# Second edge stage of a two-layer graph network: scores at step 2, half of the masks a group ahead, one-hots first on ScalarE, gathers written out, unread matmuls

**Profiler page.** The page is one execution under the profiler, slowest core; times in us unless marked ns, Lnnn a source line. Parts: engine busy times, 40 slices in busy tenths (PEclk is TensorE's granted clock), DMA queues, the critical chain, the costliest instruction groups (busy, mean ns, idle before and its releaser), DMA issues. The chain is left out here.

```text
span 1622.9 us, 30324 instructions
## 1 busy us (share of the span) xinstructions
PE 1363.6 (84%) x6912; PEld 955.8 (59%) x6913; DVE 1125.8 (69%) x2052; ACT 870.4 (54%) x2145; POOL 796.3 (49%) x809
## 2 busy tenths in 40 slices
PE   6979999999999999859999999946777777777761
PEld 2456767676767777634666788834544555455541
DVE  5369999999999999863444422226777777777767
ACT  2367777777777777711221222256655556556622
POOL 2046666666666666610000100047777777777723
PEclk9989999999999999989999999967898888897966
DMA  4257676767676767764000144333333333333541
GB/s 160 98 143 199 189 201 188 196 188 196 189 189 194 195 191 196 170 199 158 1 1 0 54 144 151 134 117 98 101 97 94 99 97 100 97 100 94 94 42 63
DMA packets 156727, 211.73 MB, mean 130 GB/s; under 512 B 65476, under 2 KB 116872, under 8 KB 156168
## 3 DMA queue, kind: packets, MB, share of 16 engines
q0 software_dynamic: 45056, 139.90, 32.1%
q1 hardware_dynamic: 108216, 64.97, 13.8%
q10 hardware_dynamic: 3408, 6.29, 1.1%
HBM read 181.66 MB, written 29.43 MB: 130 GB/s over the span
## 5 line engine op out<-in xcount | busy, mean ns | idle before, releaser
L640 POOL DMA_INDIRECT G<-A_table,ixr x352 | 392.1, 1114 | 202.4 <-DVE hb L682 95.7
L1236 POOL DMA_INDIRECT G<-L_table,ixr x352 | 355.2, 1009 | 125.0 <-issue 90.9
L1502 PE MATMUL pw<-G,ohf 128*128 128x264 f32 x704 | 270.6, 492 | 82.7 <-DVE G L1277 81.0
L778 PE MATMUL pz<-w1e,ep 128*128 128x512 f32 x704 | 235.1, 415 | 8.5 <-DVE G L674 7.8
L674 DVE TENSOR_TENSOR G<-pz,G 128x1024 f32<-128x1024 f32 x176 | 215.0, 1221 | 30.0 <-PE pz L780 16.5
L780 PE MATMUL pz<-B,ohT 128*128 x704 | 220.0, 394 | 0.0
L1502 PEld LDWEIGHTS pw<-G,ohf 128*128 128x128 f32 x704 | 131.9, 227 | 128.9 <-issue 60.1
L792 PE MATMUL pp<-hb,oh 128*128 128x512 f32 x616 | 174.1, 404 | 32.0 <-DVE hb L682 32.0
L682 DVE SCALAR_TENSOR_TENSOR hb<-G,hb 128x1024 fp32r<-128x1024 f32 x154 | 188.0, 1221 | 2.0
L737 ACT ACTIVATE hb<-G 128x1024 fp32r<-128x1024 f32 x154 | 161.2, 1047 | 2.6 <-DVE G L674 2.6
L792 PEld LDWEIGHTS pp<-hb,oh 128*128 128x128 f32 x616 | 110.1, 188 | 81.4 <-DVE hb L682 40.4
(11 more groups left out here) (214 smaller groups left out, 1980.3 us busy)
## 6 DMA issues: line engine op xcount, KB each, us to landing
ef<-in_efT SPq DMA_DIRECT2D x178, 128.0 KB, 3.3
L_table<-row SPq DMA_DIRECT2D x20, 1056.0 KB, 4.6
G<-A_table,ixr POOLq DMA_INDIRECT x352, 4.0
G<-L_table,ixr POOLq DMA_INDIRECT x352, 2.8
A_table<-Ab ACTq DMA_DIRECT2D x20, 256.0 KB, 2.0
meta_b<-in_meta SPq DMA_DIRECT2D x184, 4.0 KB
xTs<-in_xT SPq DMA_DIRECT2D x1, 2560.0 KB, 10.0
xs<-in_x SPq DMA_DIRECT2D x1, 2560.0 KB, 19.3
```

The costliest lines, as they stand in the source:

```text
L640: pool.indirect_dma_start(G[:, j % GR, :], None, A_dram, bass.IndirectOffsetOnAxis(ap=ixr[:, j:j + 1], axis=0)).then_inc(g_in[j % GR], 16)
L778: mm(z, ep[:, j // CE % 2, j % CE * P:(j % CE + 1) * P], m.w1e[:, w, :], start=(w == 0), stop=False)
L1236: pool.indirect_dma_start(G[:, b, j, :], None, T_dram, bass.IndirectOffsetOnAxis(ap=ixr[:, b, j:j + 1], axis=0)).then_inc(g_in[b][j], 16)
L1502: last = mm(pw[:, j // 2 % 2, 0:ROW], ohf[:, 1 - b, j, :], G[:, 1 - b, j, :], start=(j % 2 == 0), stop=(j % 2 == 1))
```

**Starting point.**

| what | value |
|---|---|
| time, median of 3 (lowest, highest) | 1621.46 us (1617.84, 1625.14) |
| the profiled execution's own time | 1624.7 us |
| its span | 1622.9 us |
| PE busy | 1363.6 us (84%) |
| DVE busy | 1125.8 us (69%) |
| ACT busy | 870.4 us (54%) |
| POOL busy | 796.3 us (49%) |

**Task.**

```python
N, E = 2500, 40000          # nodes of 256 features, edges; 8 edge types, 8 heads of 32
# layer 0
h = relu(concat(x[src], x[dst], edge_attr) @ W1 + b1)
aggregated = segment_sum(h @ W2 + b2, dst)
x = layernorm(x + x + relu(concat(x, aggregated) @ W3 + b3) @ W4 + b4)
# layer 1
h_all = einsum('nf,rof->rno', x, W).reshape(8, n, 8, 32)
h_src, h_dst = h_all[edge_type, src], h_all[edge_type, dst]
scores = einsum('ehd,hd->eh', h_src, attn_src) + einsum('ehd,hd->eh', h_dst, attn_dst)
scores = where(scores > 0, scores, 0.2 * scores)
amax = maximum(segment_max(scores, dst), 0.0)
w = exp(scores - amax[dst])
w = w / (segment_sum(w, dst) + 1e-12)[dst]
x = layernorm(x + segment_sum(h_src * w[..., None], dst).reshape(n, 256))
```

**Change tried.** The gathers of GpSimd are written out for all 22 groups, read their indices in place instead of from a copy, and wait for the sums of the messages once for two steps. `SCO` goes from 5 to 2; the weights' last subtraction moves from the end of the body to step 14. The masked target scores of the first half of group n+1 are formed in body n. On ScalarE the one-hots of the next group go first and the widened one-hots (`widen`) late, the spread of targets to the end of the body before. On TensorE the one-hots are turned two at a time, the target scores stand at steps 8 to 11, 14 and 15, and ahead of some messages `keep_busy` issues matmuls whose result is overwritten unread: 14 in a group. The register loads of the tile numbers halve, since two steps share a tile.

```diff
         with ExitStack() as ctx:
             G = sb(ctx, "G1", [P, 2, GU, ROW])
-            ixr = sb(ctx, "ixr1", [P, 2, GU], U32)
...
             set1 = sem(ctx, "set1")
+            EDGE = 14
+            TURNS = (2, 3, 4, 5, 7, 8, 9, 10)
+            SCORES = (8, 9, 10, 11)
+            FILL = {0: 4, 2: 2, 4: 2, 6: 2, 10: 1, 12: 2, 14: 1}
             CH = 2
-            SCO = 5
+            SCO = 2
...
             def load_tiles(eng, regs, gi):
-                eng.load(regs, m.nt_i[0:1, bass.ds(gi * GU, GU)])
+                eng.load(regs, m.nt_i[0:1, :].rearrange("o (k two) -> o k two", two=2)[:, bass.ds(gi * (GU // 2), GU // 2), 0])
...
                 def _(pool):
-                    def gather(n, b, u):
-
-                        first = isinstance(u, int) and u == 0
-                        if not first:
-                            for j in range(GU):
-                                pool.wait_ge(g_in[b][j], u * 16)
-                        pool.sem_inc(s["gate_1"], 1)
-                        pool.tensor_copy(ixr[:, b, :], m.tab_ix[:, bass.ds(n * GU, GU)]).then_inc(s["indices_copied"], 1)
-                        pool.wait_ge(s["indices_copied"], n + 1)
-                        pool.sem_inc(s["gate_1"], 1)
+                    for n in range(GROUPS):
                         for j in range(GU):
-                            if not first:
+                            t = n * GU + j
+                            if n >= 2 and j % 2 == 0:
                                 pool.wait_ge(s["summed"], (n - 2) * (GU // 2) + j // 2 + 1)
                                 pool.sem_inc(s["gate_1"], 1)
-                            pool.indirect_dma_start(G[:, b, j, :], None, T_dram,
-                                                    bass.IndirectOffsetOnAxis(ap=ixr[:, b, j:j + 1], axis=0)
-                                                    ).then_inc(g_in[b][j], 16)
-
-                    gather(0, 0, 0)
-                    gather(1, 1, 0)
-                    gather(2, 0, 1)
-                    with pool.Fori(1, GROUPS // 2 - 1) as i:
-                        gather(i * 2 + 1, 1, i)
-                        gather(i * 2 + 2, 0, i + 1)
-                    gather(GROUPS - 1, 1, GROUPS // 2 - 1)
+                            pool.indirect_dma_start(G[:, n % 2, j, :], None, T_dram,
+                                                    bass.IndirectOffsetOnAxis(ap=m.tab_ix[:, t:t + 1], axis=0)
+                                                    ).then_inc(g_in[n % 2][j], 16)
...
                     def body(n, b, u, prev, now, nxt):
-                        c = [3]
+                        c = [4] if not isinstance(n, int) or n >= 0 else [3 + K]
+                        group = n
 
                         def do(ins):
                             c[0] += 1
                             ins.then_inc(s["dve_steps"], 1)
-                            dve.wait_ge(s["dve_steps"], n * K + c[0])
+                            dve.wait_ge(s["dve_steps"], group * K + c[0])
...
                         def accumulate(j):
                             t = (n - 1) * (GU // 2) + j // 2
-                            nt = dve.snap(regs[j], min_val=0, max_val=NT - 1)
+                            nt = dve.snap(regs[j // 2], min_val=0, max_val=NT - 1)
...
-                        def target_scores(k):
...
+                        def edge_weights():
+
+                            dve.wait_ge(s["edge_max"], n + 1)
+                            do(dve.tensor_reduce(w8[:, 0, :], pm[:, 1:4, :].rearrange("p q n -> p n q"), AX.X, ALU.add))
+                            dve.tensor_tensor(w8[:, 0, :], sc[:, 0, :], w8[:, 0, :], ALU.subtract).then_inc(s["less_max"], 1)
...
                             dve.wait_ge(rounded, n + 1)
@@ -1352,13 +1346,19 @@
                             if prev and j == 0:
                                 largest_weight()
                                 messages(0)
+                            if now and j == 1:
+                                target_scores(n, 3)
+                            if nxt and j == 13:
+                                target_scores(n + 1, 2)
                             if prev and j % CH == CH - 1 and j + 1 < GU:
                                 messages((j + 1) // CH)
                             if prev and j and j % 2 == 0:
                                 accumulate(j - 2)
+                            if nxt and j == 12:
+                                target_scores(n + 1, 0)
                             if now:
-                                if 1 <= j <= 4:
-                                    target_scores((0, 2, 1, 3)[j - 1])
+                                if j == 0:
+                                    target_scores(n, 1)
                                 if j == SCO:
                                     scores()
                                 if j == SCO + 2:
@@ -1371,15 +1371,12 @@
                                     node_max()
                                 if j == SCO + 8:
                                     less_part(mxf[:, :, :], bw[:, :, :], mx[:, 0, :, :], s["node_max_0"], s["node_max_rest"])
+                                if j == EDGE:
+                                    edge_weights()
                                 if j == SCO + 9:
                                     less_part(mx[:, 2, :, :], mxf[:, :, :], mx[:, 1, :, :], s["node_max_1"], s["node_max_parts"])
                         if prev:
                             accumulate(GU - 2)
-                        if now:
-                            dve.wait_ge(s["edge_max"], n + 1)
-                            do(dve.tensor_reduce(w8[:, 0, :], pm[:, 1:4, :].rearrange("p q n -> p n q"), AX.X, ALU.add))
-                            dve.tensor_tensor(w8[:, 0, :], sc[:, 0, :], w8[:, 0, :], ALU.subtract).then_inc(s["less_max"], 1)
-                            assert c[0] == K + 3, c
 
...
                         def widen(k):
 
-                            act.wait_ge(s["one_hots"], n * 4 + k + 1)
                             wait_count(act, s["summed"], (n - 2) * (GU // 2) + 2 * k + 2)
                             nc.scalar.activation(ohf[:, b, 4 * k:4 * k + 4, :], oh[:, b, 4 * k:4 * k + 4, :], ACT.Copy
...
 
-                        if now:
-                            turned(1, n, b)
+                        def spread(n):
                             nc.scalar.activation(sc[:, 1, :].rearrange("p (u h) -> p u h", u=GU),
                                                  m.dl[:, bass.ds(n * GU, GU)].unsqueeze(2).to_broadcast([P, GU, H]), ACT.Copy
                                                  ).then_inc(s["targets_spread"], 1)
-                            if not isinstance(n, int) or n > 0:
-                                act.wait_ge(s["node_max"], n)
+                            wait_count(act, s["node_max"], n)
                             nc.scalar.activation(cb[:, 0:H * (GU + 1)].rearrange("p (h u) -> p h u", h=H)[:, :, 1:GU + 1],
                                                  m.cont[:, bass.ds(n * GU, GU)].unsqueeze(1).to_broadcast([P, H, GU]), ACT.Copy
                                                  ).then_inc(s["cont_spread"], 1)
+
                         if nxt:
                             distances(0)
-                        for k in range(2):
-                            if now:
-                                widen(k)
-                            if nxt:
-                                one_hots(k)
-                                distances(k + 1)
+                            one_hots(0)
+                            distances(1)
                         if now:
                             copy(dT[:, :], pq[:, 1, :], s["scores_turned"], s["targets_copied"])
-                            widen(2)
+                        if nxt:
+                            one_hots(1)
+                            distances(2)
+                        if now:
+                            copy(rl[:, 0, :], pm[:, 0, :], s["step_max_turned"], s["step_max_0"])
                         if nxt:
                             one_hots(2)
                         if now:
-                            copy(rl[:, 0, :], pm[:, 0, :], s["step_max_turned"], s["step_max_0"])
+                            copy(rl[:, 1, :], rlf[:, :], s["step_max_rest"], s["step_max_1"])
                         if nxt:
                             distances(3)
-                        if now:
-                            copy(rl[:, 1, :], rlf[:, :], s["step_max_rest"], s["step_max_1"])
-                        if nxt:
+                            turned(0, n + 1, 1 - b)
                             one_hots(3)
-                            turned(0, n + 1, 1 - b)
                         if now:
                             copy(mx[:, 0, :, :], bw[:, :, :], s["node_max"], s["node_max_0"])
-                            widen(3)
+                            widen(0)
```

(84 more changed lines are left out.)

**After the run.** The edit cost 2.2% of the run time.

The changed kernel took 1656.52 us (median of four runs, 1653.46 to 1660.18) against 1621.88 us before: a ratio of 1.0216, 95% interval 1.0189 to 1.0242. It is 34.6 us slower; 1600 us was forecast.

What follows compares the result with a forecast made beforehand. GpSimd was taken as the engine without slack: 352 gathers need 461 us against about 485 us, so up to 24 us go. Less a few for late scores and unread matmuls, 21 us are saved: 1600 us, range 1584 to 1615 us.

Steps and rivals of the forecast that it cites:

- the 24 us to be won on GpSimd: Between groups on GpSimd: without the index copy and the loop, about 1.2 us a group, up to 24 us go.
- the wait of TensorE at the turn of a group: Ahead of the message matmuls: weights come out before the group ends, ending TensorE's wait of 66.3 us in 18 groups.
- Scores that wait for a gather let go late: Scores at step 2 wait for a gather let go at the end of the body before; a loss, not sized alone.
- The unread matmuls were taken at 0.25 us each: On TensorE, 14 unread matmuls a group take 3.5 us of the 5.4 us that it idles in 22.2 us.
- the way to the other side: Unread matmuls at 0.49 us, 6.9 us a group, make TensorE the limit: about 1654 us; chance of slower 0.06.

**Why the prediction was wrong.**

The forecast was 1600 us, a little over 1% faster; the kernel took 1656.52 us, 2.2% slower. Two steps of the forecast failed, the 24 us to be won on GpSimd and the wait of TensorE at the turn of a group, and the main cause of the loss stood in no step of it.

**The main cause was in no term of it.** In these traces ScalarE works its instructions in the order written, and so does TensorE with its matmuls. The change put ScalarE's second one-hots of the next group behind a copy that waits for the turned scores of the present group, and gave TensorE the order to turn those one-hots just behind the scores, ahead of the messages of steps 4 and 5. So TensorE, and behind it GpSimd's gathers, waited for work that was ready to be done earlier: ScalarE stood idle 5.47 us ahead of that copy in the group looked at. With that one instruction moved ahead of the copy, and nothing else, the changed kernel took 1632.17 us: 24 of the 34.6 us. TensorE's waits for one-hots from 1100 to 1550 us were 18.6 us, 19 times, in the changed kernel (27.8 us, 27 times, for its weight loads), none in the kernel before, and 0.5 us, twice, for the weight loads with the instruction moved; GpSimd's waits for TensorE in that stretch fell from 55.2 to 33.4 us. The move also gave back clock, as the last section shows. The Trainium skill, page "PSUM — Partial Sum Buffer", section "Engine vs sequencer instructions", says that the queues of ScalarE, VectorE and GpSimd are strictly first in, first out, and that matmuls start in program order; the trace agrees, with 0.98 us of TensorE idle for that one-hot in the group looked at. The prediction gave ScalarE no term; it was busy for 54% of the span. An engine with idle time can still hold others, if the order of its queue ties two chains together.

**GpSimd was said to be the engine without slack, and its 1.2 us between groups worth up to 24 us: the main term failed, and it measured 4.2 us.** The copy and the loop did go, and the ungated gathers stayed at 0.95 us plus 0.30 us. But with the gathers written out alone, the kernel before took 1617.48 us, 4.2 us less: GpSimd's waits for TensorE rose from 18.1 to 38.0 us, and the groups' scores followed each other every 22.30 us in place of 22.55. GpSimd was not without slack: from 1100 to 1500 us of the kernel before, 16.9 us of its idle time, 0.9 us a group, ended with TensorE's sums, on the same line from which the prediction took its gathers. The copy and the waits for it were 4.8 and 12.5 us there, 1.0 us a group. That 16 gathers, a copy and some waits add up to the time of a group did not show that the other engines would follow if GpSimd went faster.

**The weights were to be out before the turn of the group, so that TensorE would not wait there: not so.** Ahead of the first messages TensorE idled 2.73 us in a group of the kernel before, and 2.10 us in one of the changed kernel, where four unread matmuls fill 1.03 us of the same gap. The turn in the kernel before, then in the changed kernel, as timelines (start us, us, engine, line, operation; in brackets the idle time ahead and what ended it):

```profile
1352.61 2.12 PE L1502 MATMUL pw<-G,ohf 128*128 128x264 f32 x4 [2.73 <-DVE G L1277]
```

```profile
1362.60 0.31 ACT L1390 ACTIVATE w<-w 128x128 f32<-128x128 f32 x1 [2.09 <-DVE w L1336]
...
1363.37 1.03 PE L1475 MATMUL pw<-sdt,ident_b 128*128 128x512 bf16 x4
...
1365.34 0.28 DVE L1257 TENSOR_SCALAR G<-w 128x128 f32<-128x128 f32 x1 [1.59 <-issue]
...
1366.49 1.15 PE L1511 MATMUL pw<-G,ohf 128*128 128x264 f32 x4 [2.10 <-DVE G L1265]
```

The weights end at 1362.91 us, 2.4 us before VectorE takes them. What is left is VectorE's own start of a group, 1.59 us in which it waits for nothing that the profile shows; the loads of its tile numbers stand there in its program, but that they are this time is not shown. From 1100 to 1500 us TensorE's idle time ahead of message matmuls that VectorE's messages ended was 64.8 us before and 42.0 us in the changed kernel, but 67.3 us in the changed kernel without the unread matmuls, with 2.98 us at one turn: they had only filled the wait. Making the input early uncovered a wait of nearly the same length.

**Scores that wait for a gather let go late: seen, and given the right sign, but not the cause.** The scores waited for a landing in all 22 groups (44.4 us in total), against 10 before (18.0 us). Yet with the second one-hots alone moved ahead, 24 us came back while these waits stayed: 27.5 us, 20 times, from 1100 to 1550 us, against 27.3 us, 19 times. And with all one-hots moved ahead, the kernel took 1630.93 us with the scores at step 2 and 1648.72 us at step 4, where that wait was nearly gone and other waits came in.

**The unread matmuls were taken at 0.25 us each; the way to the other side was TensorE as the limit at 0.49 us each, ending at 1654 us.** The time is within 3 us of that by luck, and the mechanism is wrong: TensorE was not the limit, as it was busy for 305 us of 400, against 304 us before, and the kernel lost 24 us less with one ScalarE instruction moved and all unread matmuls in place. Without any of them the changed kernel took 1650.01 us, 6.5 us less. Four in a row took 1.03 us, 0.26 us each, as estimated; over the 400 us the 234 of them took 80.7 us of busy time, 0.34 us each and 4.8 us a group, where 3.5 us had been put down. The Trainium skill, page "TensorE: Matmul & The Clock Gate", gives 215.7 ns from start to start at 512 columns with the full clock, in the section "Wait — 56ns, not 53.3ns?"; the trace agrees, with 1.03 us for four and 0.38 us for one alone, so 0.22 us from each to the next.

What stays open: some 8 us between the kernel before and the changed one with the second one-hots moved (1.0047, 1.0028 to 1.0066), and some 12 us counting that the written-out gathers alone gave 4.2 us. The unread matmuls (6.5 us when taken out of the changed kernel) are of that size, but the two were not changed together. TensorE's waits for the scores, 9.9 us from 1100 to 1550 us in the kernel before and 26.8 us in the changed one, were still 25.2 us with the one-hots moved. What sets the 22.5 us of a group, in the kernel before and behind the move, no run shows.

**What to carry to other kernels.**

When the order inside an engine's program is changed, list for each instruction what it waits for and who waits for it; one that is ready early must not stand behind one that waits for another chain, however idle that engine is. A sum over the busiest engine gives the most that can be gained; look first how much of its idle time ends with another engine. Where three engines are within a few per cent of each other, taking about 1 us a group off one of them returned 0.2 us here (4.2 us in 22 groups). That a time agrees with a mechanism's forecast does not confirm the mechanism: 1656.52 us agreed with the 1654 us at which unread matmuls of 0.49 us each would have ended, and taking them out moved 6.5 us. An engine's idle time can also fall because other work now stands in it; count that work in before calling the wait shorter.

**What the runs showed that was not expected.**

The unread matmuls did raise TensorE's clock, and in this order it bought nothing: from 1100 to 1500 us the granted clock was 0.90 with them and 0.80 without, and the kernel without them was 6.5 us faster. Whether they pay with the one-hots moved was not run. The whole stretch without them, then two windows of the changed kernel around the scores of one group (from:to and length in us; busy us of PE, PEld, DVE, ACT and POOL with their counts; granted clock, share of the DMA engines, GB/s):

```profile
1100.00:1500.00 400.00, 292.40 (x2264) 201.18 (x2261) 281.48 (x664) 230.02 (x602) 277.14 (x276) 0.80 0.34 93
```

```profile
1369.20:1371.90 2.70, 0.58 (x4) 0.16 (x2) 0.80 (x4) 0.00 (x0) 1.91 (x3) 1.00 0.38 100
1371.90:1376.40 4.50, 3.50 (x13) 2.32 (x14) 2.42 (x6) 2.05 (x6) 2.28 (x2) 0.62 0.32 90
```

After 2.7 us with 0.58 us of work the granted clock fell to a mean of 0.62 of full, that is, to 1.2 GHz for most of the next 4.5 us, and the two message matmuls of a step took 1.09 us there, against 0.66 us at 2.4 GHz; these are the messages for which the next gather waits. From 1100 to 1550 us the messages of step 4 or 5 took 0.9 us or more in 14 of 19 groups, and in 5 of 20 with the second one-hots moved ahead, where the mean clock from 1100 to 1500 us was 0.95. So the wait for the one-hots cost its own 0.98 us a group and, in most groups, slower messages behind it; how the 24 us divide between the two no run shows.
